# A graph attention layer on eight cores: more tiles kept in DRAM, the head's accumulators scaled and added by four wide VectorE operations, and GpSimd's multiply placed beside them

## Chip, cores, metric

One Trainium2 chip, eight cores, one program on all of them; each core computes 768 of the 6144 rows and reads all of x. The metric is the device time in microseconds of the slowest core. Engines: TensorE (PE), VectorE (DVE), ScalarE (ACT), GpSimd (POOL), and SyncE (SP), which here issues every DMA.

## The reference

```python
h = jnp.einsum('ni,hif->hnf', x, W)                 # 8 heads, 512 -> 64
s1 = jnp.einsum('hnf,hf->hn', h, a1)
s2 = jnp.einsum('hnf,hf->hn', h, a2)
scores = jax.nn.leaky_relu(s1[:, :, None] + s2[:, None, :], negative_slope=0.2)
scores = jnp.where(adj[None] > 0, scores, -9.0e15)
att = jax.nn.softmax(scores, axis=-1)
out = jnp.einsum('hnm,hmf->hnf', att, h)
out = jnp.transpose(out, (1, 0, 2)).reshape(N, 8 * 64)
x = _layernorm(x + jax.nn.elu(out), axis=-1)
```

x is 6144 x 512 in float32, adj 6144 x 6144 in int32 (about 1% ones).

## The kernel before

exp(leaky_relu(s1 + s2)) is a product of a factor of the row and one of the column, with one pair of factors where s1 + s2 is positive and another where it is negative. So attention becomes two masked matmuls per head: `pos` masks (an edge, sum positive) against h weighed by exp(s2), and `neg` masks against h weighed by exp(0.2 s2). The negative accumulator is used as it is, the positive one is multiplied by the row's `ratio`, and their sum's last column is the softmax's denominator.

Projection. The 6144 nodes are 48 tiles of 128 (MT), two to a chunk of x. For each tile PE makes h (12 matmuls of 512 columns, `h_tile`) and the scores (8 small ones, `s_tile`, run up to two tiles ahead of `h_tile`). ACT splits x into a high half, DVE makes the low half (`low_x`, L514), weighs h out of PSUM into one of six buffers `big` (`weigh_neg`, L547), ACT writes the high part of `vn` (L404), DVE the low part (`low_neg`, L553). The tile m of x is split five tiles before h of tile m is read. Meanwhile DVE turns adjacency tiles, int32, into bytes (`to_bytes`, L519); `bytes_made(m)` says how many are made by loop turn m: 42 of the 48 by turn 47, the last six in steps 4, 5 and 6 of the attention. There are five buffers for adjacency tiles coming in. The weighed tiles 24 to 39 (SPILL_FROM, SPILL_TO) are written to DRAM as `weighed_rows` (`spill`, L276), from where single heads of eight tiles are read back (`load_unit`, L289).

Attention. 96 steps, 12 per head; a step is four tiles. In step s DVE makes the positive mask (`pos_mask`, L584), one of four sign tiles of the next step (`signs`, L565; ACT makes the other three, L422, up to two steps ahead), and the negative mask (`neg_mask`, L590); PE follows with 48 matmuls of 130 columns (L902). A ring of four masks lies between DVE and PE. Every second step a unit u = s // 2 + 2 (a head's eight tiles, 48 units in all) is prepared for the positive side: `join` (L602) puts its value together from `vn`, or, for tiles that were spilled, it is loaded from DRAM and there is no join; then `weigh_pos` (L612), ACT's `high_pos` (L433) and `low_pos` (L618). Units 0 to 3 are prepared before step 4.

End of a head h. In step 0 of the next head (1 for the first) ACT copies the negative accumulator to `sums` (`copy_neg`, L442), and in the step after it DVE adds ratio times the positive accumulator, 130 columns at a time (`gather`, L627), half of it ahead of the negative mask and half behind. One step on, `join_sums` (L636, L639) makes `total`, and POOL divides: maximum (L350), power (L352), and the multiply that writes `att` (L354). `total` has two slots. After the last head DVE and ACT finish with ELU, the layer norm and the check of a flag for a slow second program, which isn't run.

SP's queue is one list in order, written out by hand: loads of x, of adjacency tiles, spills, unit loads, row loads, each with its waits. A wait in it holds all that stands behind.

Of the kernel before, what the change touches and what calls it, by code (L numbers as in the profile page):

```python
# [3 lines left out]
def build(nc, x_c, x_own, adj_own, adj_t, w, a1, a2, out):  # L4
# [13 lines left out]
    ALU = mybir.AluOpType  # L18
# [4 lines left out]
    P = 128  # L23
# [13 lines left out]
    UT = 8  # L37
# [6 lines left out]
    SPILL_FROM, SPILL_TO = 24, 40  # L44
# [27 lines left out]
    with keep:  # L72
# [4 lines left out]
        with ExitStack() as ph:  # L77
            def sem(name):
                return ph.enter_context(nc.semaphore(name))
# [110 lines left out]
            neg_copied, acc_read, total_ready = sem("neg_copied"), sem("acc_read"), sem("total_ready")  # L190
# [15 lines left out]
            SPILL_LAG = 10  # L206
            assert EARLY_AT + RING * EARLY_EVERY + 1 < MT

            def bytes_made(m):

                return 0 if m < XS else (min(m, 28) - XS + 1) * 5 // 4 + max(m - 28, 0) * 2 // 3

            def read_at(h):

                return 2 if h == 0 else 1
# [33 lines left out]
            def _(sp):  # L249
# [64 lines left out]
                for m in range(bytes_made(TPC * (CHUNKS - 1)), MT):  # L314
                    if late < SPILL_TO:
                        spill(late)
                        late += 1
                    if m == MT - 1:
                        for u in range(SPILL_FROM // UT, SPILL_TO // UT):
                            load_unit(u)  # L320
                    load_adj(m)
                load_row(1)
# [17 lines left out]
            def _(pool):  # L340
# [6 lines left out]
                def divide(h):  # L347

                    pool.wait_ge(total_ready, h + 1)
                    nc.gpsimd.tensor_scalar_max(den[:], total[:, h % 2, :, F], TINY).then_inc(den_ready, 1)  # L350
                    pool.wait_ge(den_ready, h + 1)
                    nc.gpsimd.tensor_tensor(rden[:], den[:], minus_one[:], ALU.pow).then_inc(rden_ready, 1)  # L352
                    pool.wait_ge(rden_ready, h + 1)
                    nc.gpsimd.tensor_tensor(att[:, :, h, :], total[:, h % 2, :, 0:F],  # L354
                                            rden[:][:, :, None].broadcast_to([P, J, F]), ALU.mult).then_inc(att_ready, 1)
# [5 lines left out]
                for h in range(H - 1):  # L361
                    divide(h)
                for half, tiles in enumerate(ROW_HALVES):
                    at = slice(tiles[0], tiles[-1] + 1)
                    pool.wait_ge(eps_added, half + 1)
                    nc.gpsimd.tensor_tensor(rstd[:, at], spread[:, at], minus_half[:, at], ALU.pow).then_inc(pow_ready, 1)
# [4 lines left out]
            def _(act):  # L371
# [63 lines left out]
                def copy_neg(h):  # L435
                    act.wait_ge(masks_used, (h + 1) * GROUPS)
                    if h >= 1:
                        act.wait_ge(total_ready, h)
                    else:
                        act.wait_ge(near_ready, MT)  # L440
                    for half, rows in enumerate(ROW_HALVES):
                        nc.scalar.copy(sums[:, rows[0]:rows[-1] + 1, :].rearrange("p j c -> p (j c)"),  # L442
                                       psum[:, acc_bank(h, half, 1), 0:len(rows) * PAIR]).then_inc(neg_copied, 1)

# [44 lines left out]
                for s in range(RING, STEPS):  # L489
                    u = s // UPS + U_AHEAD  # L490
                    if s % UPS == UPS - 1 and u < UNITS:
                        high_pos(u)
                    if s + SIGNS < STEPS:
                        signs(s + SIGNS)
                    h, g = divmod(s, GROUPS)
                    if h >= 1 and g == read_at(h - 1) - 1:
                        copy_neg(h - 1)
                take_exp(0)
                copy_neg(H - 1)
# [9 lines left out]
            def _(dve):  # L509
# [111 lines left out]
                def gather(h, half):  # L621

                    dve.wait_ge(neg_copied, 2 * h + half + 1)
                    if h == 0 and half == 0:
                        dve.wait_ge(ratio_ready, 1)
                    for j in ROW_HALVES[half]:
                        last = nc.vector.scalar_tensor_tensor(out=sums[:, j, :], in0=acc_of(h, j, 0), scalar=ratio[:, h, j:j + 1],  # L627
                                                              in1=sums[:, j, :], op0=ALU.mult, op1=ALU.add)
                    last.then_inc(acc_read, 1)
# [118 lines left out]
                for s in range(RING, STEPS):  # L748
# [3 lines left out]
                    pos_mask(s)  # L752
                    for m in range(min(bytes_made(MT - 1) + 2 * (s - RING), MT), min(bytes_made(MT - 1) + 2 * (s - RING + 1), MT)):
                        to_bytes(m)
# [6 lines left out]
                    if h >= 1 and g == read_at(h - 1):  # L761
                        gather(h - 1, 0)
                    neg_mask(s)
                    if h >= 1 and g == read_at(h - 1):
                        gather(h - 1, 1)
                    if s > RING and s % UPS == 0 and u - 1 < UNITS:
                        low_pos(u - 1)
                    if h >= 1 and g == read_at(h - 1) + 1:
                        join_sums(h - 1)
# [4 lines left out]
                for half in range(2):  # L774
                    gather(H - 1, half)
# [356 lines left out]
```

## Time and profile before

| | us |
|---|---|
| median of three runs | 461.24 (460.73 to 480.44) |
| the profiled execution | 461.53 |
| its span, first to last instruction, core 0 | 458.7 |
| spans of the eight cores | 455.0 to 458.7 |
| DVE busy | 424.6 (93%) |
| PE busy | 409.8 (89%) |
| ACT busy | 355.5 (78%) |
| POOL busy | 27.5 (6%) |

The span has four parts: the start up to 28 us, the projection up to 154, the attention from there to 435, and an end of 23 us. TensorE's granted clock was 0.969 on average on this core. A share of busy time is an average over these parts; which engine sets the pace has to be read in each part for itself.

### The profile page before, as it was taken

To read this page: it belongs to the slowest core of one execution; us is meant where nothing else is said; L and a number is where in the kernel's file an instruction comes from. 1 tells how busy PE (TensorE), PEld (TensorE's weight loads), DVE (VectorE), ACT (ScalarE), POOL (GpSimd) and SP (SyncE) were. 2 spreads that over 40 slices of the span, in tenths; PEclk is the share of its full clock that TensorE was granted. 3 is DMA by queue.
4 is the path that set the end of the run, shared out by engine and by line. 5 is a ranking of instruction groups with operands and counts; after the bars stand their busy time and mean duration, and the time that the engine had idled before them with its cause. 6 is when DMAs were issued, how large, how long until landed. Compare 5 with 4: busy or idle time off the path is not lost.

```text
span 458.7 us, 13442 instructions; the slowest of 8 cores (455.0 to 458.7 us)
## 1 busy us (share of the span) xinstructions
PE 409.8 (89%) x5569; PEld 330.1 (72%) x5569; DVE 424.6 (93%) x786; ACT 355.5 (78%) x529; POOL 27.5 (6%) x33
## 2 busy tenths in 40 slices
PE   2779999999999999999999999999989989989900
PEld 1234444444444698989989989989989989989900
DVE  3778999999996999999999999999999999999991
ACT  4134455677775578999999999999999999999720
POOL 0000000000000000030020020020020020020010
PEclk9889999999999999999999999999999999999955
DMA  7677999978984213111351102002102102000003
GB/s 174 216 227 225 281 301 310 313 242 259 318 268 134 47 38 82 37 25 26 81 118 26 37 8 44 36 5 47 38 1 49 36 1 50 4 1 1 4 0 143
DMA packets 38499, 48.79 MB, mean 106 GB/s; under 512 B 24560, under 2 KB 24608, under 8 KB 38432
## 3 DMA queue, kind: packets, MB, share of 16 engines
q1 hardware_dynamic: 38432, 47.87, 35.7%
q8 instruction: 45, 0.74, 0.7%
q14 instruction: 22, 0.18, 0.1%
HBM read 42.01 MB, written 5.86 MB: 104 GB/s over the span
## 4 chain that ended last, share of the span: by engine, by line
DVE 51%; PE 32%; issue 7%; ACT 4%; DMA 2%; POOLq 1%; DVEq 1%; SPq 1%; POOL 0%
PE psum L856 23%; DVE pos L584 15%; DVE sign L565 9%; PE psum L902 7%; DVE neg L590 6%; DVE ring L618 5%; DVE big L602 4%; ACT sign L422 4%; DVE work L627 3%; DMA vn<-in_a 2%; DVE big L612 2%; DVE ring L514 1%; DVE big L547 1%; POOLq L77 1%; DVE near L519 1%
## 5 line engine op out<-in xcount | busy, mean ns | idle before, releaser
L422 ACT ACTIVATE sign<-s_b,s2p 128x768 int8<-128x768 f32 x294 | 250.9, 923 | 9.0 <-DVE pos L584 8.9
L902 PE MATMUL psum<-ring,pos 128*128 128x130 f16 x2304 | 162.8, 219 | 10.8 <-DVE neg L590 8.4
L902 PE MATMUL psum<-vn,neg 128*128 128x130 f16 x2304 | 161.9, 220 | 0.0
L902 PEld LDWEIGHTS psum<-ring,pos 128*128 128x128 fp8e4 x2304 | 137.8, 97 | 18.4 <-issue 15.8
L856 PE MATMUL psum<-w_hl,ring 128*128 128x512 f16 x576 | 135.8, 388 | 12.8 <-DVE ring L514 11.3
L902 PEld LDWEIGHTS psum<-vn,neg 128*128 128x128 fp8e4 x2304 | 138.2, 98 | 0.0
L856 PEld LDWEIGHTS psum<-w_hl,ring 128*128 128x128 f16 x576 | 54.1, 99 | 74.7 <-ACT ring L384 11.7
L584 DVE SCALAR_TENSOR_TENSOR pos<-sign,near 128x768 uint32<-128x768 uint32 x96 | 91.4, 952 | 0.5 <-ACT sign L422 0.5
L565 DVE TENSOR_SCALAR sign<-s_b,s2p 128x768 uint8<-128x768 f32 x90 | 58.0, 644 | 0.0
L590 DVE TENSOR_SCALAR neg<-pos 128x768 uint32<-128x768 uint32 x96 | 52.4, 546 | 0.0
L404 ACT ACTIVATE vn<-big 128x520 f16<-128x520 f32 x48 | 30.8, 642 | 25.2 <-DVE big L547 25.0
L384 ACT ACTIVATE ring<-vn 128x512 f16<-128x512 f32 x48 | 29.9, 624 | 26.3 <-PE psum L856 17.2
L514 DVE SCALAR_TENSOR_TENSOR ring<-vn,ring 128x512 f16<-128x512 f32 x48 | 32.8, 682 | 4.5 <-ACT ring L384 4.4
L433 ACT ACTIVATE ring<-big 128x520 f16<-128x520 f32 x48 | 30.6, 638 | 4.2 <-DVE big L612 4.2
L618 DVE SCALAR_TENSOR_TENSOR ring<-ring,big 128x520 f16<-128x520 f16 x48 | 32.8, 685 | 0.8 <-ACT ring L433 0.7
L553 DVE SCALAR_TENSOR_TENSOR vn<-vn,big 128x520 f16<-128x520 f16 x48 | 33.1, 689 | 0.0
L547 DVE TENSOR_TENSOR big<-psum,e_neg 128x512 f32<-128x512 f32 x48 | 32.7, 681 | 0.4 <-ACT e_neg L390 0.4
L612 DVE SCALAR_TENSOR_TENSOR big<-big,e_pos 128x520 f32<-128x520 f32 x48 | 32.8, 685 | 0.1
L602 DVE SCALAR_TENSOR_TENSOR big<-vn 128x520 f32<-128x520 f16 x32 | 21.9, 685 | 0.0
L841 PEld LDWEIGHTS psum<-wa_hl,ring 128*128 128x128 f16 x192 | 13.6, 96 | 6.8 <-ACT ring L384 1.8
L841 PE MATMUL psum<-wa_hl,ring 128*128 128x32 f16 x192 | 15.3, 177 | 1.6 <-DVE ring L514 1.6
L350 POOL TENSOR_SCALAR den<-work 128x6 f32<-128x6 f32 x7 | 2.4, 344 | 237.8 <-DVE work L636 237.8
(68 smaller groups left out, 169.9 us busy)
## 6 DMA issues: line engine op xcount, KB each, us to landing
vn<-in_x_c SPq DMA_DIRECT2D x24, 512.0 KB, 6.1
work<-in_adj_t SPq DMA_DIRECT2D x20, 384.0 KB, 6.0
adj_more<-in_adj_t SPq DMA_DIRECT2D x18, 384.0 KB, 6.4
weighed_rows<-big SPq DMA_DIRECT2D x16, 260.0 KB, 6.9
big<-weighed_rows SPq DMA_DIRECT2D x16, 260.0 KB, 3.1
s_b<-in_adj_t SPq DMA_DIRECT2D x10, 384.0 KB, 6.0
s_b<-s_rows SPq DMA_DIRECT2D x8, 384.0 KB, 3.6
vn<-in_x_own SPq DMA_DIRECT2D x6, 256.0 KB, 5.3
```

Of the source, the lines that this page charges most:

```text
L422: last = nc.scalar.activation(sign[:, s % SIGNS, t, :], s1_b[:, h % 2, :], ACT.Sign, bias=s2p[:, 0, g * G + t, h:h + 1])
L514: nc.vector.scalar_tensor_tensor(out=x_hl[:, m % XS, 1], in0=x_in[:, c % XIN, :, t * P:(t + 1) * P], scalar=X_UP, in1=x_hl[:, m % XS, 0], ...
L547: nc.vector.tensor_tensor(tile_big(m)[:, :, 0:F], psum[:, h_bank(m), :].rearrange("p (h f) -> p h f", f=F), e_neg[:, m, :][:, :, None].bro ...
L553: nc.vector.scalar_tensor_tensor(out=vn[:, m, :, F1:PAIR], in0=vn[:, m, :, 0:F1], scalar=-LOW, in1=tile_big(m), op0=ALU.mult, op1=ALU.add) ...
L565: last = nc.vector.tensor_scalar(sign[:, s % SIGNS, t, :].bitcast(u8), s1_b[:, h % 2, :], s2p[:, 1, g * G + t, h:h + 1], float(BOTH), ALU. ...
L584: nc.vector.scalar_tensor_tensor(out=words(pos, s % RING), in0=words(sign, s % SIGNS), scalar=POS * EACH_BYTE, in1=near_words(s), op0=ALU. ...
L590: nc.vector.tensor_scalar(words(neg, s % RING), words(pos, s % RING), NEG_SHIFT, POS * EACH_BYTE, ALU.logical_shift_right, ALU.bitwise_and ...
L602: nc.vector.scalar_tensor_tensor(out=unit_big(u), in0=vn[:, tiles, h, 0:F1], scalar=LOW, in1=vn[:, tiles, h, F1:PAIR], op0=ALU.mult, op1=A ...
L612: nc.vector.scalar_tensor_tensor(out=unit_big(u), in0=unit_big(u), scalar=POS_TOP * LOW / S_UP, in1=e_pos[:, tiles, h][:, :, None].broadca ...
L618: nc.vector.scalar_tensor_tensor(out=vp[:, slot_of(u), :, F1:PAIR], in0=vp[:, slot_of(u), :, 0:F1], scalar=-LOW, in1=unit_big(u), op0=ALU. ...
L856: last = nc.tensor.matmul(psum[:, h_bank(m), :], x_hl[:, m % XS, xh, k, :], w_hl[:, wh, k, :], start=k == 0 and n == 0, stop=k == KT - 1 a ...
L902: last = nc.tensor.matmul(acc_of(h, j, side), mask[:, s % RING, t, j * P:(j + 1) * P].bitcast(f8), values, start=first and j == rows[0], s ...
```

## The change

- SPILL_TO goes from 40 to 48: tiles 24 to 47 are written to DRAM and read back, 24 units instead of 16. `weighed_rows` grows by half.
- `bytes_made` makes more adjacency tiles early: 27 for 20 instead of 5 for 4 up to turn 28, then 3 for 4 instead of 2 for 3; 46 by turn 47, with two left for step 4.
- SP's last loop of the projection issues two spills for each adjacency load, then the remaining spills, then the loads of units 3, 4 and 5, and then the row of head 1.
- `copy_neg` is gone. `gather(h)` is four DVE operations of 128x390: for each half of the rows the positive accumulator times the broadcast ratio into `sums`, then for each half the negative accumulator plus `sums`. It stands whole in step 3 of the next head, behind the positive mask; `join_sums` in step 4.
- POOL's `divide` is cut in two. The multiply, `take_att(h - 1)`, waits for the positive mask of step 3 of head h + 1, where `gather(h)` begins, and so comes a head later than before; only that of head 6 follows its division at once.

```diff
-    SPILL_FROM, SPILL_TO = 24, 40
+    SPILL_FROM, SPILL_TO = 24, 48
...
+            GATHER_AT = 3
...
-                return 0 if m < XS else (min(m, 28) - XS + 1) * 5 // 4 + max(m - 28, 0) * 2 // 3
+                return 0 if m < XS else (min(m, 28) - XS + 1) * 27 // 20 + max(m - 28, 0) * 3 // 4
...
                 for m in range(bytes_made(TPC * (CHUNKS - 1)), MT):
-                    if late < SPILL_TO:
+                    for n in range(2):
                         spill(late)
                         late += 1
-                    if m == MT - 1:
-                        for u in range(SPILL_FROM // UT, SPILL_TO // UT):
-                            load_unit(u)
                     load_adj(m)
+                for m in range(late, SPILL_TO):
+                    spill(m)
+                for u in range(SPILL_FROM // UT, SPILL_TO // UT):
+                    load_unit(u)
...
+                def take_att(h):
+
                     pool.wait_ge(rden_ready, h + 1)
                     nc.gpsimd.tensor_tensor(att[:, :, h, :], total[:, h % 2, :, 0:F],
...
                 for h in range(H - 1):
+                    if h >= 1:
+                        pool.wait_ge(pos_ready, (h + 1) * GROUPS + GATHER_AT + 1)
+                        take_att(h - 1)
                     divide(h)
+                take_att(H - 2)
...
-                def copy_neg(h):
-                    act.wait_ge(masks_used, (h + 1) * GROUPS)
...
-                    for half, rows in enumerate(ROW_HALVES):
-                        nc.scalar.copy(sums[:, rows[0]:rows[-1] + 1, :].rearrange("p j c -> p (j c)"),
-                                       psum[:, acc_bank(h, half, 1), 0:len(rows) * PAIR]).then_inc(neg_copied, 1)
...
-                def gather(h, half):
-
-                    dve.wait_ge(neg_copied, 2 * h + half + 1)
-                    if h == 0 and half == 0:
+                def gather(h):
+
+                    dve.wait_ge(masks_used, (h + 1) * GROUPS)
+                    if h == 0:
                         dve.wait_ge(ratio_ready, 1)
-                    for j in ROW_HALVES[half]:
-                        last = nc.vector.scalar_tensor_tensor(out=sums[:, j, :], in0=acc_of(h, j, 0), scalar=ratio[:, h, j:j + 1],
-                                                              in1=sums[:, j, :], op0=ALU.mult, op1=ALU.add)
-                    last.then_inc(acc_read, 1)
+                    for half, rows in enumerate(ROW_HALVES):
+                        at, wide = slice(rows[0], rows[-1] + 1), len(rows) * PAIR
+                        nc.vector.tensor_tensor(sums[:, at, :],
+                                                psum[:, acc_bank(h, half, 0), 0:wide].rearrange("p (j c) -> p j c", j=len(rows)),
+                                                ratio[:, h, at][:, :, None].broadcast_to([P, len(rows), PAIR]), ALU.mult).then_inc(scaled, 1)
+                    for half, rows in enumerate(ROW_HALVES):
+                        at, wide = slice(rows[0], rows[-1] + 1), len(rows) * PAIR
+                        dve.wait_ge(scaled, 2 * h + half + 1)
+                        nc.vector.tensor_tensor(sums[:, at, :],
+                                                psum[:, acc_bank(h, half, 1), 0:wide].rearrange("p (j c) -> p j c", j=len(rows)),
+                                                sums[:, at, :], ALU.add).then_inc(acc_read, 1)
...
                     pos_mask(s)
+                    if h >= 1 and g == GATHER_AT:
+                        gather(h - 1)
...
-                    if h >= 1 and g == read_at(h - 1):
-                        gather(h - 1, 0)
                     neg_mask(s)
-                    if h >= 1 and g == read_at(h - 1):
-                        gather(h - 1, 1)
...
-                    if h >= 1 and g == read_at(h - 1) + 1:
+                    if h >= 1 and g == GATHER_AT + 1:
                         join_sums(h - 1)
...
-                for half in range(2):
-                    gather(H - 1, half)
+                gather(H - 1)
```

## Rows read from the trace of the kernel before

**Rows 1.** The page, chain of work that ended last: shares of the span by engine.

```profile
DVE 51%; PE 32%; issue 7%; ACT 4%; DMA 2%; POOLq 1%; DVEq 1%; SPq 1%; POOL 0%
```

**Rows 2.** Stretches: length, busy (count) of PE, PEld, DVE, ACT, POOL; clock, DMA share, GB/s.

```profile
56.00:90.00 34.00, 33.55 (x243) 16.51 (x244) 33.33 (x66) 18.93 (x44) 0.00 (x0) 1.00 0.98 308
...
140.00:146.00 6.00, 6.00 (x51) 3.04 (x50) 2.68 (x5) 3.62 (x7) 0.00 (x0) 1.00 0.45 147
...
163.20:412.00 248.80, 238.77 (x4067) 231.95 (x4065) 248.54 (x428) 240.38 (x310) 24.07 (x21) 1.00 0.15 36
...
256.80:291.80 35.00, 33.82 (x580) 32.88 (x578) 34.97 (x62) 34.16 (x45) 3.40 (x3) 1.00 0.12 29
```

**Rows 3.** Timeline of DVE, two plain steps: start, us, engine, line, operation, tiles.

```profile
208.74 0.94 DVE L584 SCALAR_TENSOR_TENSOR pos<-sign,near 128x768 uint32<-128x768 uint32 x1
...
211.47 0.68 DVE L602 SCALAR_TENSOR_TENSOR big<-vn 128x520 f32<-128x520 f16 x1
212.08 0.60 DVE L565 TENSOR_SCALAR sign<-s_b,s2p 128x768 uint8<-128x768 f32 x1
...
214.30 0.94 DVE L584 SCALAR_TENSOR_TENSOR pos<-sign,near 128x768 uint32<-128x768 uint32 x1
```

**Rows 4.** Timeline of all engines around a gather and a GpSimd multiply.

```profile
225.82 0.84 ACT L442 COPY work<-psum 128x390 f32<-128x390 f32 x2
...
226.83 0.85 DVE L627 SCALAR_TENSOR_TENSOR work<-psum,ratio,work 128x130 f32<-128x130 f32 x3
...
234.89 1.26 POOL L354 TENSOR_TENSOR vn<-work,rden 128x384 f32<-128x384 f32 x1
235.38 1.19 DVE L565 TENSOR_SCALAR sign<-s_b,s2p 128x768 uint8<-128x768 f32 x1
...
261.84 0.86 DVE L627 SCALAR_TENSOR_TENSOR work<-psum,ratio,work 128x130 f32<-128x130 f32 x3
```

**Rows 5.** Groups by line and shape: busy us, mean ns | idle before, releaser.

```profile
L514 DVE SCALAR_TENSOR_TENSOR ring<-vn,ring 128x512 f16<-128x512 f32 x48 | 32.8, 682 | 4.5 <-ACT ring L384 4.4
L547 DVE TENSOR_TENSOR big<-psum,e_neg 128x512 f32<-128x512 f32 x48 | 32.7, 681 | 0.4 <-ACT e_neg L390 0.4
...
L636 DVE SCALAR_TENSOR_TENSOR work<-work 128x390 f32<-128x390 f32 x8 | 4.4, 548 | 0.0
```

**Rows 6.** Entry into the loop on DVE; then landing of spills (L276), of unit loads (L289).

```profile
153.00 0.68 DVE L547 TENSOR_TENSOR big<-psum,e_neg 128x512 f32<-128x512 f32 x1
...
160.59 1.31 DVE L612 SCALAR_TENSOR_TENSOR big<-big,e_pos 128x520 f32<-128x520 f32 x2
...
166.99 0.55 DVE L519 TENSOR_SCALAR near<-adj_more 128x768 uint8<-128x768 int32 x1
...
DMA to landing us min/median/max: 4.0/6.9/8.2
...
DMA to landing us min/median/max: 2.8/3.1/4.7
```

**Rows 7.** Timeline of PE in the projection; in brackets the idle time before, and its releaser.

```profile
56.45 0.18 PE L841 MATMUL psum<-wa_hl,ring 128*128 128x32 f16 x1 [0.76 <-DVE ring L514]
...
56.65 2.75 PE L856 MATMUL psum<-w_hl,ring 128*128 128x512 f16 x12
59.44 2.75 PE L856 MATMUL psum<-w_hl,ring 128*128 128x512 f16 x12
```

**Rows 8.** Timeline of the last steps and the last gather.

```profile
417.69 0.55 DVE L590 TENSOR_SCALAR neg<-pos 128x768 uint32<-128x768 uint32 x1
...
418.36 0.70 PEld L902 LDWEIGHTS psum<-ring,pos 128*128 128x128 fp8e4 x12
...
431.98 0.73 PEld L902 LDWEIGHTS psum<-ring,pos 128*128 128x128 fp8e4 x12
...
434.97 0.87 ACT L442 COPY work<-psum 128x390 f32<-128x390 f32 x2 [2.79 <-PE psum L902]
435.50 1.64 DVE L627 SCALAR_TENSOR_TENSOR work<-psum,ratio,work 128x130 f32<-128x130 f32 x6
```

More of the change, by code:

```diff
@@ L189, in build @@
             pos_ready, masks_ready, masks_used = sem("pos_ready"), sem("masks_ready"), sem("masks_used")
-            neg_copied, acc_read, total_ready = sem("neg_copied"), sem("acc_read"), sem("total_ready")
+            scaled, acc_read, total_ready = sem("scaled"), sem("acc_read"), sem("total_ready")
             den_ready, rden_ready = sem("den_ready"), sem("rden_ready")
@@ L206, in build @@
             SPILL_LAG = 10
+            GATHER_AT = 3
             assert EARLY_AT + RING * EARLY_EVERY + 1 < MT
             def bytes_made(m):
-                return 0 if m < XS else (min(m, 28) - XS + 1) * 5 // 4 + max(m - 28, 0) * 2 // 3
-            def read_at(h):
-                return 2 if h == 0 else 1
+                return 0 if m < XS else (min(m, 28) - XS + 1) * 27 // 20 + max(m - 28, 0) * 3 // 4
             def early(m):
@@ L433, in high_pos @@
                     nc.scalar.mul(vp[:, slot_of(u), :, 0:F1], unit_big(u), 1.0 / LOW).then_inc(vp_high, 1)
-                def copy_neg(h):
-                    act.wait_ge(masks_used, (h + 1) * GROUPS)
[L437 to L440, printed above, removed]
-                    for half, rows in enumerate(ROW_HALVES):
-                        nc.scalar.copy(sums[:, rows[0]:rows[-1] + 1, :].rearrange("p j c -> p (j c)"),
-                                       psum[:, acc_bank(h, half, 1), 0:len(rows) * PAIR]).then_inc(neg_copied, 1)
                 def take_exp(part):
@@ L495, in _ @@
                     h, g = divmod(s, GROUPS)
-                    if h >= 1 and g == read_at(h - 1) - 1:
-                        copy_neg(h - 1)
                 take_exp(0)
-                copy_neg(H - 1)
                 take_exp(1)
```

## The prediction

> **What bounds the kernel now.** I read the chain of work that ended last, then busy time in stretches, then the timelines of the stretches the edits touch. The chain is half VectorE (DVE) and a third TensorE (PE) [rows 1]. In stretches: while the projection runs, PE is busy in every microsecond (34.00 less 0.45 from 56 to 90 us, 6.00 of 6.00 from 140 to 146), and DVE has 3.3 us to spare just before its end; in the attention loop, 163.2 to 412 us, DVE is busy 248.54 of 248.80, PE 238.77 and ScalarE (ACT) 240.38 [rows 2]. So an operation taken from DVE before about 146 us is worth nothing, one taken from it in the loop is worth its whole time, and one taken from ACT in the loop nothing by itself, until DVE falls to ACT's level.
>
> The loop has 96 steps, 12 per head. Two plain steps with a join take 5.56 us (208.74 to 214.30) [rows 3]. One head takes 35.01 us, from the gather at 226.83 to that at 261.84 [rows 4]. An operation of 0.94 or 0.68 us is followed 0.07 to 0.08 us before its end, so each costs its duration less 0.075 us; that is how durations are turned into costs below.
>
> **The change, part by part.**
>
> 1. Joins. Tiles 40 to 47 now come from DRAM too, so the unit with u mod 6 = 5 of each of 8 heads needs no join. A join is 0.69 us, costs 0.61 [rows 3], and all eight stand at steps 6, 18 to 90. Does step 90 still count? Its negative mask ends at 418.24 and PE begins on it at 418.36; the five steps from there to 431.98 take 13.62, 2.72 each: PE is at its own pace only from step 90 on [rows 8]. So all count: 8 x 0.61 = -4.9 us.
>
> 2. Conversions to bytes. bytes_made(47) goes from 42 to 46. Four of the six conversions that stand in steps 4 to 6 move ahead of 146 us. In the loop each takes 0.55 and costs 0.47 [rows 6]: -1.9 us. In the projection they add 1.9 us to a DVE that waits 3.3 us at its end [rows 2]. One place isn't covered: at 56.45 PE waited 0.76 us for DVE's low half of tile 15 [rows 7]. At that point the new formula has made 13 tiles where the old had made 12, so this low half is 0.47 later and PE with it, for good: +0.5 us (0 to 0.5).
>
> 3. Gather. Before: six operations of 0.33, three of them in 0.85 us from 226.83, at a cost of 0.79, so 1.58 a head [rows 4]. After: four of 128x390, two reading one accumulator and a broadcast ratio, two another accumulator and sums. No such row exists; the nearest is 128x390 from SBUF at 548 ns, above it 128x512 from PSUM with a broadcast factor at 681 [rows 5]. That is 0.47 to 0.61 each in cost; I take 0.47, since 512 columns from PSUM (681) and from SBUF (682) take the same and so only the size matters. 4 x 0.47 = 1.88, +0.3 a head, seven heads in the loop: +2.1 us (+2.1 to +6.0). The wait on scaled costs nothing: the producer is always two operations back.
> The Trainium skill, "VectorE: DVE Perf Modes", section "The TRN2 errata", gives a PSUM source 62 cycles more than an SBUF one, which speaks against reading both accumulators on DVE and would add, as an estimate, some 65 ns to each of 28 operations, 1.8 us. This case's 681 against 682 ns doesn't show that difference.
>
> 4. ACT copies. Two copies a head, 0.84 us together at 225.82 [rows 4], leave ACT. That is 0.74 in cost, so ACT's work of 34.16 a head [rows 2] falls to 33.4; PE's is 12 x 2.72 = 32.7. DVE stays above both, see the sum. Nothing of it counts in the loop, but it is what keeps ACT from becoming the limit.
>
> 5. Place. The gather moves from step 1 of a head (2 in the first) to step 3, between positive mask and sign, and it then waits for head h's last matmuls, which pos_mask of that same step has already waited for: no new wait. PE's next mask is 1.9 us late there, but PE has 1.2 us of idle a head and is not the limit [rows 2]. The accumulators it frees are needed nine steps later. SP's queue: the loads of units 11, 17, ... stand behind a row load that waits for the signs of the last head but one; such a unit is wanted at step 2u-4 and its slot is free at 2u-14, ten steps or 28 us earlier, against 3.1 us to land [rows 6]. Hidden. ACT: the steps without a join are now 2 to 7, where DVE needs 5.56 - 0.61 = 4.95 for two and ACT 33.4 / 6 = 5.57; the gather of 1.9 lies in their midst and the joining of sums (0.55) behind it, so over the six DVE needs 14.9 + 1.9 + 0.6 = 17.4 and ACT 16.7. ACT doesn't get in front of it.
>
> 6. GpSimd multiply. Now: at 234.89 GpSimd begins its 1.26 us, and DVE's sign at 235.38 takes 1.19 [rows 4], not the usual 0.60 [rows 3]: 0.59 lost a head, seven times. After: six of the seven multiplies wait for pos_mask of step 3 and so start with the gather, and last 1.26 us against its 1.88. If an operation with one input in PSUM isn't held, 6 x 0.59 = -3.5 us. No row shows one beside a multiply, so the bounds are -3.5 and 0. I take -3.5: the sign that was held reads SBUF only.
> The Trainium skill, "SBUF — State Buffer", section "SBUF: two separate sides", says that GpSimd and DVE exclude each other on a shared port pair when the DVE operation is in a two-port mode or has two SBUF inputs. By that rule the gather goes free and the sum is as here; the held sign agrees.
>
> 7. Entry into the loop. Unit 3's load now stands behind the spills of tiles 38 to 47. Spill 45 can go once DVE has weighed tile 45 (153.00 + 0.68), spill 47 two tiles on, before spill 45 lands. A spill lands in 4.0 to 8.2 us, a unit load in 2.8 to 4.7 [rows 6]. With the queue then near empty (0.45 of DMA from 140 to 146 [rows 2]): 153.8 + 4.2 = 158.0, + 3.1 for the load and 0.4 for the issue = 161.5. DVE wants unit 3 with the second of the two operations at 160.59, at 161.2 [rows 6] (the 0.5 of part 2 moves both). I take +0.3 (0 to 5.5, both at their longest).
>
> 8. End. Before: copy from 434.97, DVE from 435.50 for 1.64 [rows 8]. After: DVE from 435.0 for 1.9. -0.2 us.
>
> Sum: -4.9 - 1.9 + 0.5 + 2.1 - 3.5 + 0.3 - 0.2 = -7.6. A head: 35.01 - 0.61 + 0.30 - 0.59 = 34.1, above ACT's 33.4 and PE's 32.7. The profiled run took 461.53 (span 458.7), 0.3 over the median 461.24: 453.9 and 453.6. I say **453.8**.
>
> **The rivals.**
> - *The multiply still holds DVE.* The port might be taken by any DVE operation. For: nothing shows the contrary. Against: the held ones were SBUF to SBUF. Then +3.5: 457.3. Chance 0.12.
> - *The entry stalls.* Spills 45 to 47 and the last adjacency load crowd the queue, unit 3 is 2 to 5 us late, DVE stands. For: the path is new, its margin is nil. Against: the DMA share falls to 0.45 there. 455.5 to 459. Chance 0.17.
> - *Four operations cost more than six.* A PSUM source or the broadcast factor makes each row longer; by the 681 ns row at most 0.61 each, +3.9: 457.7; against it stands 681 beside 682 ns [rows 5]. Chance 0.05. ("VectorE: DVE Perf Modes" of the Trainium skill, by the estimate in part 3, would put it at 455.6.)
> - *Slower.* DMA runs at 0.98 of its time and 308 GB/s from 56 to 90 us [rows 2]. A tile of the projection brings 262 KB of x (128x512 of 4 bytes) and so far 1.25 tiles of adjacency, 393 KB each (128x768), 753 KB; with 1.35 it is 793, 5% more, and spills follow for eight tiles longer. If an adjacency load lands late, DVE stands at a conversion, with the low half of x behind it and PE behind that. At PE's pace of 2.79 us a tile (56.65 to 59.44) [rows 7] 793 KB are 284 GB/s, under the 308 that are had. To eat the 7.6 gained, the 25 tiles from 56 to 126 us would have to take 0.3 us more each, 3.09: it turns slower where less than 257 GB/s are had. Chance 0.04, 462 to 466.
> - *ACT becomes the limit.* At 33.4 against 34.1 it has 0.7 a head in hand; were the signs to couple worse, up to 0.7 x 7 = 5 us would be lost: 456 to 458. Chance 0.05.
> - *More than forecast.* No shift in the projection, the seventh multiply hidden too: 452.4. Chance 0.07.
> - Forecast: 0.50, its own range 452.8 to 455.2.
>
> **Numbers.** The bounds that are likely sit between 452.4 and 457.7; with the longer half of the entry stall and the slower case outside, the range is 452.0 to 458.0. Two per cent is 9.2 us, about what a measurement can tell from no change. Faster than 452.0 takes every favourable bound and some: 0.11. Slower than 470.5: 0.01; the slower rival mostly stays within 2%. Within: 0.88.
>
> **What would show it.** Right: 24 joins; gathers 34.1 us apart; DVE still without idle time in the loop; each of the four gather operations near 548 ns; sign rows at 0.60 but for one near the end; two conversions after the projection. Wrong: multiplies of 1.26 us beside gather rows longer than 0.6 (first rival); DVE idle before L612 of unit 3 (second); ACT without idle time and DVE waiting for signs (fifth); PE waits in the projection above 0.76 + 0.5.

## The result, and the profile after

The changed kernel takes 454.51 us (median; 453.77 to 482.66 over 4 runs) beside 461.31 for the kernel before; the ratio is 0.9851, with a 95% interval of 0.982 to 0.9883. So it is 1.5% faster, 6.8 us, where 453.8 were forecast. The topmost run of each of the two, as of some kernels below, is one in which cores of a die had a lower clock throughout; the ratios leave such runs out, and without them the two medians are 453.78 and 461.24, 7.5 us apart, and those below at most 0.2 us lower. Timed once more, beside other kernels, the changed kernel took 453.77 (ratio 0.9833, 0.9808 to 0.9858).

The profiled execution took 453.77, with a span of 450.3 on core 0. First the chain of work that ended last, which answers to [rows 1]:

```profile
ACT 4%; DVE 4%; issue 1%; POOLq 1%; POOL 0%; DVEq 0%
ACT sign L427 3%; POOLq L77 1%; DVE vn L655 1%; DVE stats L662 1%; ACT vn L445 1%; ACT vn L443 1%; DVE pos L576 0%; POOL rstd L371 0%; DVE work L635 0%; DVE work L620 0%; DVE mv L794 0%; DVE big L604 0%; DVE vn L645 0%; DVE work L626 0%; DVE neg L582 0%
```

Its shares cover a tenth of the span: it can't be followed back far, and says only that the end runs through ACT's signs and the ELU. So the stretches have to be read instead, core 0, columns as in [rows 2]: the two of the projection, the loop, and one head.

```profile
56.00:90.00 34.00, 34.00 (x244) 16.62 (x243) 32.25 (x65) 19.67 (x45) 0.00 (x0) 1.00 0.99 308
140.00:146.00 6.00, 6.00 (x44) 2.94 (x42) 3.05 (x8) 3.12 (x7) 0.00 (x0) 1.00 0.40 130
163.20:404.00 240.80, 233.91 (x4070) 231.62 (x4068) 240.59 (x403) 234.43 (x298) 18.25 (x18) 1.00 0.20 44
256.00:290.15 34.15, 33.15 (x580) 32.82 (x578) 34.12 (x58) 33.15 (x44) 2.97 (x3) 1.00 0.16 38
```

DVE is still the bound of the loop, 240.59 of 240.80 us. DMA moved no more per second from 56 to 90 us than before (308 GB/s). The head, from gather to gather, has become 34.15 us instead of 35.01. Here are all engines but PE around the second gather, which answers to [rows 4], then DVE and GpSimd (POOL) where the last multiply stands, and the last gather:

```profile
225.95 0.95 DVE L576 SCALAR_TENSOR_TENSOR pos<-sign,near 128x768 uint32<-128x768 uint32 x1
226.82 1.03 DVE L620 TENSOR_TENSOR work<-psum,ratio 128x390 f32<-128x390 f32 x2
226.99 0.83 POOL L355 TENSOR_TENSOR vn<-work,rden 128x384 f32<-128x384 f32 x1 [24.92 <-DVE pos L576]
...
227.77 1.03 DVE L626 TENSOR_TENSOR work<-psum,work 128x390 f32<-128x390 f32 x2
...
228.71 0.61 DVE L557 TENSOR_SCALAR sign<-s_b,s2p 128x768 uint8<-128x768 f32 x1
...
406.50 1.26 POOL L355 TENSOR_TENSOR vn<-work,rden 128x384 f32<-128x384 f32 x1
407.00 1.18 DVE L557 TENSOR_SCALAR sign<-s_b,s2p 128x768 uint8<-128x768 f32 x1
...
423.31 3.31 DVE L655 SCALAR_TENSOR_TENSOR vn<-vn 128x448 f32<-128x448 f32 x6
426.54 1.03 DVE L620 TENSOR_TENSOR work<-psum,ratio 128x390 f32<-128x390 f32 x2
427.48 1.03 DVE L626 TENSOR_TENSOR work<-psum,work 128x390 f32<-128x390 f32 x2
428.42 0.62 DVE L662 BATCH_NORM_STATS2 stats<-vn 128x6 f32<-128x448 f32 x1
```

A gather costs DVE 228.71 - 226.82 = 1.89 us. The multiply takes 0.83 us, from 226.99 to 227.82. So it lies beside the first two of the four operations, which read the accumulator in PSUM and the ratio in SBUF, and is over when the additions begin. It lengthens neither: the two take 1.03 us, as the two additions do. Only the last multiply, which follows its division at once, meets a sign and makes it 1.18.

The projection and the entry into the loop, on DVE:

```profile
37.59 0.19 DVE L521 COPY s1c<-psum 128x16 f32<-128x16 f32 x1 [0.69 <-PE psum L839]
...
159.67 1.31 DVE L604 SCALAR_TENSOR_TENSOR big<-big,e_pos 128x520 f32<-128x520 f32 x2
```

Unit 3 (the second of the pair at 159.67) is there in time. Two conversions follow, not six.

Where the 8.4 us of core 0's span went (458.7 to 450.3), cut at the first and last weighing out of PSUM and at the gathers of the first and last head:

| stretch, core 0 | before | after | |
|---|---|---|---|
| start, up to the first weighing | 30.33 | 29.52 | -0.8 |
| first to last weighing | 125.09 | 124.96 | -0.1 |
| to the gather of head 0 | 38.80 | 38.19 | |
| six heads, gather to gather | 207.65 | 204.91 | |
| to the last gather | 33.63 | 28.96 | three stretches: -8.0 |
| end | 23.20 | 23.76 | +0.6 |

The start differs from execution to execution and core to core (25.9 to 30.6 us in these two; the means of the eight cores are 28.8 before and 28.5 after), so nothing is read from it. The first gather stands one step later in the changed kernel, the next six two steps, so only the sum of the three middle stretches compares: 280.08 and 272.06.

### The profile page after: what moved, and what is told of

It is laid out like the page before. It is cut to its first block and busy times, and to the rows that moved or that the text cites. A ratio compares the mean times of both kernels' runs of the same rounds, so it can differ in the third digit from the quotient of the medians.

```text
span 450.3 us, 13421 instructions; the slowest of 8 cores (445.8 to 450.6 us)
## 1 busy us (share of the span) xinstructions
PE 404.1 (90%) x5569; PEld 329.0 (73%) x5569; DVE 418.7 (93%) x762; ACT 347.5 (77%) x513; POOL 25.4 (6%) x33
## 5 line engine op out<-in xcount | busy, mean ns | idle before, releaser
L557 DVE TENSOR_SCALAR sign<-s_b,s2p 128x768 uint8<-128x768 f32 x90 | 55.8, 620 | 0.0
L837 PEld LDWEIGHTS psum<-wa_hl,ring 128*128 128x128 f16 x192 | 13.5, 96 | 7.3 <-ACT ring L389 1.9
L594 DVE SCALAR_TENSOR_TENSOR big<-vn 128x520 f32<-128x520 f16 x24 | 16.7, 694 | 0.0
L839 PEld LDWEIGHTS psum<-wa_hl,ring 128*128 128x128 f16 x192 | 11.7, 96 | 4.6
```

What stands on the lines that cost most here:

```text
L557: last = nc.vector.tensor_scalar(sign[:, s % SIGNS, t, :].bitcast(u8), s1_b[:, h % 2, :], s2p[:, 1, g * G + t, h:h + 1], float(BOTH), ALU. ...
```

## The experiments

All times are medians; each ratio is to the kernel before, timed on the same chip in the same series.

| kernel | us | ratio (95%) | a head |
|---|---|---|---|
| changed kernel | 454.51 | 0.9851 (0.982 to 0.9883) | 34.15 |
| changed kernel, again | 453.77 | 0.9833 (0.9808 to 0.9858) | 34.15 |
| joins alone | 459.32 | 0.9942 (0.9916 to 0.9968) | 34.40 |
| gather alone | 464.02 | 1.0058 (1.004 to 1.0075) | 35.40 |
| multiply put back | 456.60 | 0.9886 (0.9861 to 0.991) | 34.72 |
| conversions put back | 457.44 | 0.9905 (0.9873 to 0.9936) | 34.15 |
| gather at step 1 | 453.76 | 0.9828 (0.9804 to 0.9852) | 34.15 |
| copies on ACT, late | 457.80 | 0.9912 (0.9888 to 0.9935) | 34.76 |
| copies on ACT, early | 451.22 | 0.978 (0.9744 to 0.9816) | 33.83 |
| tiles 16 to 47 | 452.86 | 0.9806 (0.9776 to 0.9836) | 33.54 |
| the same, again | 452.79 | 0.9797 (0.977 to 0.9824) | 33.54 |
| the same, conversions later | 451.28 | 0.9772 (0.9749 to 0.9795) | 33.54 |
| that, with copies on ACT early | 453.71 | 0.9801 (0.9774 to 0.9827) | 33.67 |

### Joins alone

The kernel before, with tiles up to 47 through DRAM:

```diff
-    SPILL_FROM, SPILL_TO = 24, 40
+    SPILL_FROM, SPILL_TO = 24, 48
...
-                    if late < SPILL_TO:
-                        spill(late)
-                        late += 1
+                    for n in range(2):
+                        if late < SPILL_TO:
+                            spill(late)
+                            late += 1
```

> The kernel before with tiles 40 to 47 spilled too, nothing else: gather, copies, conversions and multiply as before. Theory (DVE sets the pace of the loop, each join is worth its whole time): a head takes 35.01 - 0.61 = 34.40 us, eight joins give -4.9, the late unit 3 costs 0 to 0.5, so 456.4 to 456.9 us. Rival (ScalarE, busy 34.16 a head with its two copies, is reached first): heads of 34.6 to 35.0, 458 to 461. Rival (entry stalls): 458 or more, with DVE idle before the weighing of unit 3.

Measured 459.32. The heads are 35.01 - 34.40 = 0.61 us shorter, as costed. But by the ratio the whole gains only 2.7 us, so 2.2 of the 4.9 are missing, and DVE's timeline at the entry and at the end shows both places (core 0):

```profile
161.52 0.70 DVE L613 SCALAR_TENSOR_TENSOR big<-big,e_pos 128x520 f32<-128x520 f32 x1 [2.31 <-DMA big<-weighed_rows]
...
420.94 0.96 DVE L585 SCALAR_TENSOR_TENSOR pos<-sign,near 128x768 uint32<-128x768 uint32 x1 [0.42 <-ACT sign L423]
...
423.42 0.96 DVE L585 SCALAR_TENSOR_TENSOR pos<-sign,near 128x768 uint32<-128x768 uint32 x1 [0.52 <-ACT sign L423]
```

DVE stands 1.5 to 3.3 us for unit 3, by core (its cause is looked at in the next experiment). And the eighth join, at step 90, gave nothing: before, DVE waited for ACT's signs once at the end (0.50 at 427.43), here it waits twice, and the stretch to the last gather is 33.58 against 33.63. ACT's work was not the limit in the heads: no wait for it stands there.

### Conversions put back

The changed kernel with the old `bytes_made` (5 for 4, then 2 for 3), and the unit loads ahead of the last adjacency load, since that load now waits for a conversion in the loop:

> The changed kernel with the old formula for the conversions, 42 of 48 before the attention; the loads of units 3 to 5 go ahead of the last adjacency load, as they must then. Theory: four conversions come back into steps 4 to 6, +1.9 us, and the projection gives nothing back since they were hidden in DVE's waits there: 456.4. Rival (as forecast, the projection was 0.5 longer for them): 455.9, with the projection 0.5 shorter. Rival (the DMA queue of the projection was relieved by fewer early loads): below 455.5.

Measured 457.44, some 3 us more than the changed kernel rather than 1.9. Heads are 34.15, unchanged, and all of it lies between the last weighing and the first gather, 41.52 against 38.19 on core 0. DVE waiting for unit 3, SP's issues ahead of it, and the stretches from 154 to 158 us, core 0:

```profile
158.60 0.70 DVE L604 SCALAR_TENSOR_TENSOR big<-big,e_pos 128x520 f32<-128x520 f32 x1 [1.37 <-DMA big<-weighed_rows]
```

```profile
150.01 0.42 SPq L258 DMA_DIRECT2D work<-in_adj_t  x1
150.85 1.53 SPq L273 DMA_DIRECT2D weighed_rows<-big  x2
152.43 0.49 SPq L258 DMA_DIRECT2D work<-in_adj_t  x1
153.16 4.21 SPq L286 DMA_DIRECT2D big<-weighed_rows  x3
```

```profile
154.00:156.00 2.00, 2.00 (x38) 1.95 (x36) 1.29 (x3) 0.65 (x1) 0.00 (x0) 1.00 0.97 258
156.00:158.00 2.00, 2.00 (x37) 2.00 (x37) 1.19 (x2) 0.65 (x1) 0.00 (x0) 1.00 0.97 200
```

and SP in the changed kernel, core 0, and there the stretch right behind the issue of unit 3's load (this core runs 3.1 us later: its last weighing begins at 154.48, the other's at 151.35):

```profile
147.72 0.42 SPq L258 DMA_DIRECT2D s_b<-in_adj_t  x1
149.45 6.06 SPq L273 DMA_DIRECT2D weighed_rows<-big  x4
155.75 2.95 SPq L286 DMA_DIRECT2D big<-weighed_rows  x3
```

```profile
156.00:158.00 2.00, 2.00 (x39) 2.00 (x37) 1.61 (x3) 0.36 (x1) 0.00 (x0) 1.00 0.58 141
```

41.52 - 38.19 = 3.33 is 1.37 of standing and 1.96 for four conversions (costed at 1.9). So moving the conversions has two effects, the second not foreseen: it takes 1.9 us off the loop, and it takes adjacency tiles out of the way of the last spills and the unit loads. With the old formula two tiles of 393 KB are issued at 150.01 and 152.43, one right ahead of the unit loads, and DMA is busy 0.97 of its time while unit 3 is on its way; in the changed kernel the last one is issued at 147.72, 6.8 us ahead of the last weighing, and DMA is busy 0.58 of the 2 us behind the issue of unit 3's load (0.96 in the 2 us after that, with the loads of units 4 and 5 out). The issue itself is a smaller part: 1.8 us behind the last weighing (153.16) against 1.3 (155.75). DVE stood for 1.0 to 2.3 us here, by core, not at all on seven cores of the changed kernel and for 0.43 on core 5. That it is the sharing of DMA, and not another thing in the queue, is read from these rows; no run isolates it.

### Multiply put back

```diff
-                    if h >= 1:
-                        pool.wait_ge(pos_ready, (h + 1) * GROUPS + GATHER_AT + 1)
-                        take_att(h - 1)
...
-                take_att(H - 2)
+                    take_att(h)
```

> The changed kernel with GpSimd's multiply put back right behind its division, so that it runs beside DVE's masks and signs instead of beside the gather. Theory (the multiply holds a DVE operation with SBUF inputs for some 0.59 us and holds none that reads PSUM): heads go from 34.15 to 34.74, six multiplies cost 3.5, 458.0 us, multiplies 1.26 us long instead of 0.83. Rival (the gain came from the four wide operations, not from the place of the multiply): heads stay at 34.15 and the time at 454.5.

Measured 456.60, heads of 34.72: 0.57 more than 34.15, and over six heads 208.38 against 204.91, 3.5 us. The medians differ by only 2.1 to 2.8. They go by the slowest core, whose start varies; the mean span of the eight cores, over the runs that the ratios use, is 452.1 against 448.8, 3.3 us. The held row, DVE and POOL:

```profile
236.56 1.26 POOL L355 TENSOR_TENSOR vn<-work,rden 128x384 f32<-128x384 f32 x1
237.05 1.19 DVE L554 TENSOR_SCALAR sign<-s_b,s2p 128x768 uint8<-128x768 f32 x1
```

That is the pair of [rows 4] again, and it is gone where the multiply lies beside the gather. The first rival falls.

### Gather alone

The kernel before with only the four wide operations at step 3 (no copies, multiply at once, tiles 24 to 39, conversions as before):

> The kernel before with the new gather alone: four operations on DVE in step 3, no ScalarE copies; spills, conversions and the multiply (at once) as before. Theory (DVE sets the pace, four wide operations cost 1.88 and six narrow ones 1.58): heads of 35.31, +2.1 in the loop and +0.3 at the end, 463.7 us: by itself this part makes the kernel slower. Rival (the copies on ScalarE were what held the loop): heads below 35.0 and 458 to 461.

Measured 464.02, 2.4 us slower than before, heads of 35.40. Groups of the gather's lines, and the place of the multiply:

```profile
L616 DVE TENSOR_TENSOR work<-psum,ratio 128x390 f32<-128x390 f32 x16 | 8.2, 552 | 0.0
L622 DVE TENSOR_TENSOR work<-psum,work 128x390 f32<-128x390 f32 x16 | 8.2, 551 | 0.0
```

```profile
238.59 1.26 POOL L354 TENSOR_TENSOR vn<-work,rden 128x384 f32<-128x384 f32 x1
239.08 1.33 DVE L590 SCALAR_TENSOR_TENSOR big<-vn 128x520 f32<-128x520 f16 x1
```

551 ns, as the 548 of [rows 5] for the size and not the 681: the third rival falls. The head is 0.39 longer, of which 1.89 - 1.57 = 0.32 is the gather; and the multiply now meets a join, which it makes 1.33 instead of 0.69 us, 0.64 where the sign lost 0.59.

### Gather at step 1

`GATHER_AT = 1` instead of 3, in the changed kernel.

> The changed kernel with the gather (and the multiply beside it and the joining of the sums behind it) at step 1 of the next head instead of step 3. Theory (part 5: the place costs nothing): PE follows DVE's masks by no more than the ring of four masks, so at step 1 the last matmuls of the head before are done or all but done when the positive mask is; DVE has no idle time ahead of the gather, heads stay 34.15, 454.5 us. Rival (the place matters, since the gather waits for both masks of the head's last step and the positive mask only for one of them): DVE waits for PE before each gather, up to the 1.4 us that PE needs for one mask, seven times: heads of up to 35.5, up to 464; PE would also wait for the accumulators' masks.

Measured 453.76 beside 453.77 for the changed kernel in the same series, heads of 34.15 both, and the multiply takes 0.83 beside the gather there too. No wait stands before the gather. In the heads the place as such costs and brings nothing; the rival falls. Only near the end DVE waits twice for a sign of ACT (0.42 and 0.52 us), where it waits once (0.50 at 418.45) with the gather at step 3.

### Copies on ACT, late and early

The changed kernel, but ACT copies the negative accumulator again and DVE gathers with six operations, at step 3. The one line in which the two kernels differ:

```diff
-                    if h >= 1 and g == GATHER_AT - 1:
+                    if h >= 1 and g == (1 if h == 1 else 0):
                         copy_neg(h - 1)
```

First the late one:

> The changed kernel, but ACT copies the negative accumulator again (two of 0.42 us a head) and DVE gathers with the six operations of before, at step 3; joins, conversions and the multiply's place stay as changed. Theory (part 4 of the prediction: the copies had to leave because ACT is next): DVE alone would need 34.15 - 1.88 + 1.58 = 33.85 a head; ACT, busy 33.15 us of 34.15 in the changed kernel, would be busy 33.15 + 0.84 = 33.99. So ACT sets the pace: heads of 34.0 to 34.15, DVE with idle time before masks for ACT's signs in each head, 453.5 to 454.5 us, hardly different from the changed kernel. Rival (the four wide operations are simply a cost of 0.3 us a head, and ACT has room): heads of 33.85, no idle time of DVE in the heads, 454.5 - 7 x 0.3 = 452.4.

Measured 457.8, heads of 34.76: neither. ACT and DVE, core 0, and the stretch of one head:

```profile
228.34 0.85 ACT L447 COPY work<-psum 128x390 f32<-128x390 f32 x2
228.85 1.66 DVE L633 SCALAR_TENSOR_TENSOR work<-psum,ratio,work 128x130 f32<-128x130 f32 x6 [0.84 <-ACT work L447]
...
236.20 5.07 ACT L427 ACTIVATE sign<-s_b,s2p 128x768 int8<-128x768 f32 x6 [0.67 <-DVE pos L589]
```

```profile
263.61:298.38 34.77, 33.16 (x580) 32.82 (x578) 33.89 (x60) 33.91 (x45) 2.98 (x4) 1.00 0.16 37
```

DVE waits 0.84 us in every head for ACT, and ACT 0.19 and 0.67 us for DVE; neither is full. The head is DVE's own work, 33.9, plus its wait. ACT makes signs up to two steps ahead, so a copy written at its step 2 comes out behind signs that nobody needs yet. Hence the early one:

> The kernel with ACT's copies and six operations at step 3 (heads of 34.76, DVE waiting 0.84 us a head for the copies), with one thing moved: ACT's two copies stand at step 0 of the next head in its order (1 for the first), as in the kernel before, not at step 2. Theory A (the copies stood behind signs that ACT makes two steps ahead, so the gather waited for their place and not for ACT's total work, which is 33.99 us of 34.76): DVE finds the copies made, no wait at the gather, heads fall to DVE's own 33.85 or to ACT's 33.99, 452.5 to 453.5 us. Theory B (ACT is the limit with the copies wherever they stand): the wait moves to signs, heads stay at 34.4 to 34.76, 456 to 458.

Measured 451.22, heads of 33.83, the ratio 0.978. Theory A holds. DVE and ACT, then the head:

```profile
222.66 0.85 ACT L447 COPY work<-psum 128x390 f32<-128x390 f32 x2
...
227.71 1.66 DVE L633 SCALAR_TENSOR_TENSOR work<-psum,ratio,work 128x130 f32<-128x130 f32 x6
```

```profile
261.53:295.37 33.84, 33.16 (x580) 32.82 (x578) 33.81 (x60) 33.80 (x45) 2.97 (x3) 1.00 0.17 38
```

The copies are done 4 us before they are wanted, and DVE doesn't wait in a head. So the four wide operations, one of the change's own parts, cost 34.15 - 33.83 = 0.32 us a head and buy nothing at this number of joins. Without them the change would have brought 2.2% instead of 1.5 to 1.7.

### Tiles 16 to 47 through DRAM

The changed kernel with 32 units without a join (`SPILL_FROM` 16, no `join(2)`).

> The changed kernel with tiles 16 to 47 through DRAM instead of 24 to 47: 32 units of 48 without a join. Theory (a join is worth 0.61 us wherever it stands in the loop, as long as ACT keeps up): heads of 34.15 - 0.61 = 33.54, still above ACT's 33.15 of busy time, so 454.5 - 8 x 0.61 = 449.6, and up to 1 us more where units 2 and 3 are late at the entry: 449.6 to 450.6. Rival 1 (ACT): with 0.4 us a head left ACT's signs begin to arrive late, heads of 33.6 to 33.9, DVE idle before masks: 451 to 452.5. Rival 2 (DMA): 16 more spills of 266 KB and 8 unit loads more in a projection in which DMA is busy 0.97 of its time, so that adjacency tiles come late, DVE stands before conversions and PE behind it: 4.3 MB at 306 GB/s are up to 14 us for the whole, of which the part ahead of 126 us, about half, would show: up to 456.

Measured 452.86, and 452.79 in a second series:

> The kernel with tiles 16 to 47 through DRAM, unaltered, on the same chip as the one beside it: 452.9 us, heads of 33.54, the projection longer than 125.1 us on most cores.

The heads do what a join is worth, 34.15 - 33.54 = 0.61. But first to last weighing takes 125.2 to 129.2 us on the eight cores (124.2 to 126.1 in the changed kernel). DVE and PE on the slowest core of the second series, core 7, and its stretches of 2 us:

```profile
90.25 0.56 DVE L511 TENSOR_SCALAR near<-adj_more 128x768 uint8<-128x768 int32 x1 [4.13 <-DMA adj_more<-in_adj_t]
92.24 0.56 DVE L511 TENSOR_SCALAR near<-work 128x768 uint8<-128x768 int32 x1 [1.43 <-DMA work<-in_adj_t]
...
93.33 0.68 DVE L506 SCALAR_TENSOR_TENSOR ring<-vn,ring 128x512 f16<-128x512 f32 x1
```

```profile
88.53 2.75 PE L851 MATMUL psum<-w_hl,ring 128*128 128x512 f16 x12
94.12 0.19 PE L836 MATMUL psum<-wa_hl,ring 128*128 128x32 f16 x1 [2.83 <-issue]
...
94.33 4.25 PE L851 MATMUL psum<-w_hl,ring 128*128 128x512 f16 x12
```

```profile
92.00:94.00 2.00, 0.00 (x0) 0.00 (x0) 1.76 (x4) 0.00 (x0) 0.00 (x0) 1.00 0.93 295
94.00:96.00 2.00, 1.88 (x13) 0.81 (x14) 1.93 (x7) 1.32 (x4) 0.00 (x0) 0.50 1.03 384
```

An adjacency tile lands late, DVE stands 4.13 us at its conversion with the low half of x behind it (93.33 to 94.01), and PE stands 2.83 us until that is done (94.12). Then TensorE's clock is granted at 0.50, 1.2 GHz, and twelve matmuls take 4.25 instead of 2.75 us: 2.83 + 1.50 = 4.33, about what this core's 129.24 us are longer than 125.1. On core 0, where PE stood 1.78 us (until 91.22), the clock stayed at 1.00 and the stretch is 2.0 longer. It is the mechanism of the rival told as *slower*. The changed kernel has its first half too: DVE waits 1.02 and 0.52 us for adjacency tiles at 87.82 and 88.90 on core 0 (2.04 and 0.39 on core 6), where it had waited for none before. But it spends on that only time in which it had waited for PE (0.79, 0.87 and 0.56 us at 90.32, 112.66 and 123.82 before), so PE doesn't stand.

So the same with fewer conversions asked for early:

```diff
-                return 0 if m < XS else (min(m, 28) - XS + 1) * 27 // 20 + max(m - 28, 0) * 3 // 4
+                return 0 if m < XS else (min(m, 28) - XS + 1) * 5 // 4 + max(m - 28, 0) * 16 // 19
```

> The kernel with tiles 16 to 47 through DRAM, with fewer conversions asked for early: 5 for 4 tiles up to turn 28 (as before the change) instead of 27 for 20, and 16 for 19 after it instead of 3 for 4; 46 by turn 47 as there. Theory (its heads gain 0.61 each as computed, but DVE stands 1.6 to 3.7 us before the conversions at 88 to 104 us, for adjacency tiles that land late beside the added spills): with about two tiles less asked for by turn 28, 0.8 MB at 300 GB/s are 2.6 us of DMA moved from before 91 us to after 104, so those waits mostly go, the projection falls from 126.6 and 128.9 us to 125 to 126 and the time from 452.9 to 450.5 to 451.5. Rival (DMA is full until 126 us, at 0.99, and the waits only move): 452.5 to 454.

Measured 451.28 (ratio 0.9772, 0.9749 to 0.9795), 452.79 for the other in the same series. First to last weighing is down to 123.7 to 126.2 us on all cores; DVE still waits for adjacency tiles there (1.62 at 87.29 on core 0), but PE stands for it on core 4 alone, 0.75 us at 103.87. What remains is the entry: units 2 and 3 come late by 1.94 and 0.67 us on core 0.

Last, the two better kernels in one, to see whether ACT has room:

> The two better kernels in one: tiles 16 to 47 through DRAM with the conversions later, and ACT's copies early with six operations at step 3 instead of the four wide ones. DVE's own work falls to 33.54 - 0.30 = 33.24 us a head; ACT with its copies was busy 33.95 of 34.00 us at heads of 33.83. Theory (ACT has nothing left at 33.83, so the four wide operations, which free 0.84 us of ACT for 0.3 of DVE, pay as soon as further joins leave): ACT is now the limit, heads stay near 33.8, DVE waits for ACT's signs about 0.6 us a head, and the time is 7 x 0.3 = 2.1 over the one with the wide operations, 453.3. Rival (part of ACT's busy time at 33.83 is slack that closes up when DVE hurries it): heads of 33.24 to 33.5, 449.2 to 451.

```profile
259.81:293.48 33.67, 33.10 (x580) 32.81 (x578) 33.27 (x60) 33.67 (x45) 2.97 (x3) 1.00 0.21 46
```

```profile
258.93 0.96 DVE L589 SCALAR_TENSOR_TENSOR pos<-sign,near 128x768 uint32<-128x768 uint32 x1 [0.35 <-ACT sign L427]
```

453.71, heads of 33.67 (the first 34.25, or 34.54 on two cores): ACT is busy in every microsecond of a head and DVE waits for a sign. So ACT with its copies needs 33.67, by 0.13 more than the 33.54 of the kernel with wide operations. The theory holds in kind, but it had put the limit at 33.8. Of the 2.4 us between the medians of the two, which come from different series, the six heads are 202.58 - 201.24 = 1.3 on core 0, and the ratios differ by as much; the rest isn't traced, and the ratios' intervals overlap.

## Why the prediction was right, and where it wasn't

The forecast was 453.8, measured were 454.51 and 453.77. From 146.15 us to the last gather, parts 1 to 3, 6 and 7 came to -7.9 on paper and -8.0 in the trace (289.35 to 281.33 from the last read of the scores). By its parts:

1. **Joins, -4.9.** Right: 0.61 a head. "So all count" holds only where ACT's signs are early enough at the end; in the kernel with the joins alone the one at step 90 brought 0.05. In the changed kernel, without ACT's copies, it counts: 28.96 to the last gather against 29.61 in the kernel with the gather alone. PE's pace, by which the part decided it, was not what mattered there.
2. **Conversions, -1.9 in the loop, +0.5 in the projection.** The first is right (1.96). The second did not come on seven of the eight cores: from the first weighing to the last read of the scores it is 115.82 before and 115.69 after on core 0. Here is what DVE waited for PE there before (in the changed kernel it is the 0.69 at 37.59), and then PE's wait for the low half of tile 15 on core 5 of the changed kernel and on core 0 of the one with the conversions put back:

```profile
38.55 0.19 DVE L529 COPY s1c<-psum 128x16 f32<-128x16 f32 x1 [1.30 <-PE psum L843]
```

```profile
54.63 0.18 PE L837 MATMUL psum<-wa_hl,ring 128*128 128x32 f16 x1 [1.23 <-DVE ring L506]
```

```profile
52.38 0.18 PE L837 MATMUL psum<-wa_hl,ring 128*128 128x32 f16 x1 [0.76 <-DVE ring L506]
```

   On core 0 the added conversions lie in DVE's wait of 1.30 us, which is 0.69 now, and PE's wait at tile 15 is 0.88 where 0.76 + 0.47 was computed. The step that failed is "this low half is 0.47 later": it looked for cover at the place of the wait, not at every place of DVE's queue ahead of it. What makes that cover is PE's slow start: the first twelve wide matmuls behind the first weighing take 4.31 us on core 0, at a granted clock of 0.50 from 30.27 to 32.27 (5.30 on core 6, where DVE's wait is 1.86). On core 5 they take 2.76 at a clock of 1.00, DVE has no such wait, and the step comes out as computed: PE waits 1.23 = 0.76 + 0.47, and first to last weighing is 124.17 us against 123.70 on that core 0 with the old formula, whose start was as fast. That doesn't set the time, since such a core's stretch is still 0.8 us shorter than most. That the move also clears the way for the unit loads (1.0 to 2.3 us) was not seen.
3. **Gather, +2.1.** 0.32 a head measured against 0.30, with operations of 559 and 557 ns on core 0. The Trainium skill, "VectorE: DVE Perf Modes", section "The TRN2 errata", would have made an operation with a PSUM source 65 ns longer than one without, by the estimate of the prediction. The join of the sums, from SBUF at the same size (L635), took 561 ns in that profile; no difference shows.
4. **ACT copies, 0.** In the loop their removal changed nothing, as said. "It is what keeps ACT from becoming the limit" is wrong: with the copies ACT needs 33.67 a head, and DVE without the wide operations 33.83. The prediction took ACT's 34.16 of busy time before as its need. The same 45 instructions are busy 34.16 us in a head of 35.00, 33.80 in one of 33.84 and 33.67 in one of 33.67.
5. **Place.** No new wait in the heads, and there step 1 is worth the same as step 3. ACT didn't get in front.
6. **Multiply, -3.5.** Right: 0.57 over six heads, with the seventh (407.00) still held as said. The gather goes free; what lies beside the multiply are its two operations on PSUM and the ratio in SBUF. By the rule of the Trainium skill on the shared ports ("SBUF — State Buffer", section "SBUF: two separate sides") it should; the 0.83 us beside the gather, against 1.26 where a sign or a join is held, agrees.
7. **Entry, +0.3.** 0 on seven cores, 0.43 on one. The second rival, the stall, did occur where adjacency loads stood close ahead of the unit loads: 1.5 to 3.3 us with the joins alone, 1.0 to 2.3 with the old conversions. With its new `bytes_made` and the unit loads behind the last adjacency load the change escapes it, which the step had not counted.
8. **End, -0.2.** +0.3 (the mean of the eight cores' ends is 22.98 before and 23.17 after; core 0's +0.6 is partly the spread between cores). The step assumed that DVE is free at the end once PE is. Before as after, DVE comes to the last gather straight from the ELU (3.30 us of L656 until 435.59, of L655 until 426.62), and that chain hangs on ACT's last signs. So what counts is the gather's own length, 1.88 against 1.57.

The misses of parts 2, 7 and 8 nearly cancel (+0.5 and +0.3 not taken, 0.5 lost at the end: -0.3), so it is luck that the sum is closer than its steps.

## What to carry to other kernels

An engine's busy time in a stretch is not its need: it shrinks when the engine is hurried, so before DVE pays 0.3 us to spare ACT 0.8, let ACT run full once and read what it takes. Where an engine works ahead, an operation that another waits for belongs early in its order; two steps of its place were worth 0.9 us a head here. And when transfers are moved ahead into a stretch where DMA is full, look at what DVE has queued behind the conversion that waits for them, since PE's standing still can cost once more in its clock.

## What the runs showed of the hardware that was not expected

- With tiles 16 to 47 through DRAM, after 2.83 us without a matmul on core 7, TensorE's granted clock fell from 1.00 to 0.50 (94 to 96 us; 0.65 from 96 to 98, then 1.00): twelve matmuls in 4.25 us instead of 2.75. That stall of PE in the projection cost half as much again. After 1.93 us without one on core 5 of that kernel's first series twelve took 4.22 (0.67 from 94 to 96, 0.50 to 98); after 1.78 us on core 0 of the second the clock stayed at 1.00.
- A GpSimd multiply beside a join (f16 in, f32 out, both in SBUF) costs DVE 0.64 us, beside a sign 0.59; beside operations with one source in PSUM and the other in SBUF nothing, and it takes 0.83 us itself instead of 1.26, waiting included.
- Six operations of 130 columns cost 1.57 us, four of 390 columns 1.89, for the same sums once the copy has been made by ACT: 0.26 and 0.47 each.
